# Eps through the Square of the FFN's norms, h1 by halves of the experts, and a new order of all engines

## The chip, the cores and the metric

The kernel runs on one Trainium2 chip, on all 8 cores, each with its own 32 of the 256 images and no exchange between cores. The metric is the device time in microseconds of the slowest core; lower is better. The kernel before took 298.99 us, the median of three runs (298.19 to 300.65).

A core has a tensor engine (PE), a vector engine (DVE), a scalar engine (ACT), GpSimd (POOL) and a queue that issues transfers (SP). Each works through its own list of instructions in order; semaphores let one wait for another.

## The reference

```python
x = x + conv_attn(groupnorm(x))            # 7x7 window attention, 16 heads, 49 tokens per image
t = tokens(x)
t = t + attn(ln_t(t))                      # causal attention over 49 tokens, one head of 256
t = t + ffn(ln_t(t))                       # 4 experts, the top 2 by a gate

def _layernorm(x, g, b):                   # in the FFN, after W1 and after W2 of each expert
    m = jnp.mean(x, axis=-1, keepdims=True)
    v = jnp.mean(jnp.square(x - m), axis=-1, keepdims=True)
    return (x - m) * jax.lax.rsqrt(v + 1e-5) * g + b

def expert(w1, bb1, gg1, bbe1, w2, bb2, gg2, bbe2):
    h = jax.nn.relu(_layernorm(xf @ w1 + bb1, gg1, bbe1))
    return _layernorm(h @ w2 + bb2, gg2, bbe2)
```

## The kernel before, in words

A core has 1568 tokens of 256 features. The stages A (group norm, qkv), B (window attention, first layer norm) and C (second attention) go over 4 blocks of 8 images (392 tokens). The stages D (layer norm, gate, W1) and E (W2, weighting by the gate) go over 5 blocks of the FFN: four of 384 tokens, that is 3 tiles of 128, and a tail of 32 tokens in one tile. The second attention writes its result to DRAM and the FFN reads it back, since the blocks differ.

The weights of W1, W2, b1 and b2 are centred at the start, so that every product already has mean zero over its 256 features, and the variance is the mean of the squares alone.

In an FFN block, `h1` multiplies one tile of tokens by the W1 of two experts (one bank of 512 columns, six matmuls in split precision). `h1_sq` on ACT squares the two halves of the bank and sums them into `h1_ss`; `h1_var` on DVE makes `ss / 256 + eps`; `h1_rstd` on POOL raises it to -0.5; `h1_scale` on ACT multiplies the bank by it into `h_tok`. `turn_h` on PE transposes `h_tok` by 128 features of all tiles of the block (8 steps `turn_h:b:k`, k = 0 to 3 for the experts 0 and 1, 4 to 7 for 2 and 3), `h_out` on ACT applies g1, be1 and the ReLU, `z` on PE multiplies by W2. Then `z_sq` (ACT), `z_var` (DVE), `z_rstd` (POOL), `combine` (DVE, times the gate's weight and g2 into `tmp`) and `gather` (POOL, adds `tmp` to `acc`). In the profile all `rsqrt` are one line, L1737, told apart by their names (`h_r`, `z_r`, `ln_r`).

The index of a step `h1:b:i` is 2 x tile + half of the experts; `z:b:i` is already half x tiles + tile. `turn_h` waits for all of the block's `h1_scale`.

Products go to a ring of six PSUM banks (`IN_RING`): a step takes the bank of the sixth step before it in the ring, and waits (`take`) until that one has been read. The scores of the window attention have two banks of their own (`s_ps`).

What each engine does in what order comes from one table, `SCHEDULE`: each entry is `step:block:index`, and every engine runs the entries of its own steps in the table's order. The ring's banks follow from the same table.

Of the kernel before, what the change touches and what calls it, by code (L numbers as in the profile page):

```python
# [125 lines left out]
project:0:1 probs_out:0:7 gn_center:1:0 attend:0:2 attend:0:3 out_hi:0:2 ln1_shift:0:0 b1_center:0:0 load_xf:2:0
out_hi:0:3 w1_sums:0:0 ln1_norm:0:0 gn_scale:1:0 turn_xn1:0:0 out_lo:0:2 b1_off:0:0 qkv:1:0 out_lo:0:3 residual:0:1
qkv:1:1 w2_center:0:0 zero_ffn:0:0 gn_square:2:0 b1_shift:0:0 xn1_out:0:0 qkv:1:2 w2_center:0:1 q_out:1:0 w2_off:0:0
q_out:1:1 gn_sums:2:0 qkv:1:3 ln1_rstd:0:1 k_out:1:0 xn1_lo:0:0 gn_stat:2:0 b2_off:0:0 project:0:2 project:0:3
k_out:1:1 ln1_shift:0:1 residual:0:2 w1_sums:0:1 residual:0:3 ln1_rstd:0:2 ln1_norm:0:1 gate_bias:0:0 scores:1:0  # L130
ln1_shift:0:2 gn_moments:2:0 ln1_norm:0:2 ln1_rstd:0:3 b2_hi:0:0 v:1:0 add_rpb:1:0 gn_rstd:2:0 row_max:1:0 scores:1:1
gn_center:2:0 v:1:1 add_rpb:1:1 load_xf:3:0 shift:1:0 load_xt:1:0 row_max:1:1 exp:1:0 scores:1:2 gn_scale:2:0
v_place:1:0 turn_xn1:0:1 w2_center:0:2 shift:1:1 turn_xn1:0:2 qkv:2:0 xn1_out:0:1 ln1_shift:0:3 b1_shift:0:1
ln1_norm:0:3 add_rpb:1:2 w2_off:0:1 xn1_out:0:2 qkv:2:1 gn_square:3:0 xn1_lo:0:1 sum_probs:1:0 v_place:1:1 scores:1:3
w1_bias:0:0 exp:1:1 turn_xn1:0:3 qkv:2:2 q_out:2:0 sum_probs:1:1 scale_probs:1:0 q_out:2:1 xn1_out:0:3 qkv:2:3
k_out:2:0 xn1_lo:0:2 xn1_lo:0:3 row_max:1:2 u:0:0 add_rpb:1:3 shift:1:2 u:0:1 u_out:0:0 row_max:1:3 v1:0:0 u_out:0:1
b2_lo:0:0 k_out:2:1 gn_sums:3:0 shift:1:3 score1:0:0 turn_probs:1:0 scale_probs:1:1 mask1:0:0 turn_probs:1:1
# [1796 lines left out]
```

## Time and profile before

| what | us |
|---|---|
| median of 3 runs | 298.99 |
| profiled execution, its own time | 298.95 |
| its span, slowest core (core 2) | 297.2 |
| spans of the 8 cores | 293.5 to 297.2 |
| PE busy | 259.6 (87%) |
| DVE busy | 200.3 (67%) |
| ACT busy | 197.1 (66%) |
| POOL busy | 193.3 (65%) |

The busy time is the sum of the intervals in which an engine has an instruction; waits on semaphores are not in it. The profiled execution lies 1.75 us over its span and 0.04 us below the median of the runs. A stretch is written as A:B, in microseconds from the start of the span.

### The profile page before, as it was taken

Reading aid. Unit: us, or ns where it says so; the run is one execution under the profiler, and the core shown is the slowest. Engines: PE = TensorE matmul, PEld = TensorE weight load, DVE = VectorE, ACT = ScalarE, POOL = GpSimd, SP = SyncE. Lnnn points to the kernel's source line nnn. Section 1 sums busy time; section 2 is a strip of 40 time slices with the busy share of each in tenths; the row PEclk is TensorE's granted clock in tenths of the full one; section 3 lists DMA queues with packets and bytes.
Section 4 is the critical chain, followed back from the end, with each engine's and each line's share of the span. In section 5 each row is a group of like instructions: output and inputs, shape, how many; then the busy total and the mean of one; then the engine's idle time right before and its main releaser. Section 6 shows DMA issues by size and latency. Waiting matters only on the chain.

```text
span 297.2 us, 6795 instructions; the slowest of 8 cores (293.5 to 297.2 us)
## 1 busy us (share of the span) xinstructions
PE 259.6 (87%) x2238; PEld 211.9 (71%) x2238; DVE 200.3 (67%) x554; ACT 197.1 (66%) x540; POOL 193.3 (65%) x204
## 2 busy tenths in 40 slices
PE   0396959999979989999999999999998799969980
PEld 0253848465767856978888988899886688768760
DVE  3316798999998798999863664576757265461553
ACT  3082375476972979588889968659558854886640
POOL 6317588747677837887967148834877428843785
PEclk9996786999997999999999999999999799979996
DMA  6996000204000011101400000301110100010001
GB/s 163 260 318 189 0 0 3 57 1 110 0 2 3 2 55 56 55 3 36 127 3 0 3 2 1 107 2 53 55 57 0 53 7 1 1 53 2 0 0 60
DMA packets 11998, 14.15 MB, mean 48 GB/s; under 512 B 1386, under 2 KB 11096, under 8 KB 11964
## 3 DMA queue, kind: packets, MB, share of 16 engines
q1 hardware_dynamic: 11964, 13.72, 16.2%
q8 instruction: 18, 0.29, 0.4%
q14 instruction: 16, 0.13, 0.1%
HBM read 10.51 MB, written 3.21 MB: 46 GB/s over the span
## 4 chain that ended last, share of the span: by engine, by line
PE 64%; DVE 14%; issue 8%; POOL 7%; ACT 3%; DMA 1%; POOLq 0%; DVEq 0%; ACTq 0%
PE ring_ps L1002 12%; PE ring_ps L720 6%; PE ring_ps L721 6%; PE ring_ps L722 6%; PE ring_ps L985 5%; PE ring_ps L835 4%; PE s_ps L822 4%; PE ring_ps L790 4%; PE ring_ps L804 4%; POOL acc L1888 3%; PE ring_ps L946 2%; POOL h_r L1737 2%; PE ring_ps L850 2%; PE ring_ps L996 2%; PE ring_ps L923 1%
## 5 line engine op out<-in xcount | busy, mean ns | idle before, releaser
L1002 PE MATMUL ring_ps<-w,h 128*128 128x256 f32 x208 | 49.2, 379 | 0.5 <-ACT h L1262 0.5
L1002 PEld LDWEIGHTS ring_ps<-w,h 128*128 128x128 f32 x208 | 39.4, 190 | 6.2 <-ACT h L1262 0.8
L1888 POOL TENSOR_TENSOR acc<-acc,tmp 128x256 f32<-128x256 f32 x52 | 37.9, 729 | 8.4 <-issue 1.4
L1830 POOL TENSOR_TENSOR prob<-prob,rden 128x784 f32<-128x784 f32 x16 | 25.4, 1589 | 13.3 <-DVE rden L1497 13.1
L1823 POOL TENSOR_TENSOR logit<-logit,lmax 128x784 f32<-128x784 f32 x16 | 26.6, 1665 | 8.0 <-DVE lmax L1488 8.0
L1273 ACT ACTIVATE z_sq_out<-ring_ps 128x256 bf16<-128x256 f32 x52 | 19.5, 384 | 16.8 <-PE ring_ps L1002 16.7
L790 PE MATMUL ring_ps<-xn,wqkv 128*128 128x392 f32 x64 | 24.6, 527 | 6.9 <-DVE xn L1466 6.4
L1737 POOL TENSOR_TENSOR h_r<-h_vpe,minus_half 128x2 f32<-128x2 f32 x26 | 18.0, 698 | 17.3 <-DVE h_vpe L1682 17.2
L1234 ACT ACTIVATE h_sq_out<-ring_ps 128x256 bf16<-128x256 f32 x52 | 19.5, 385 | 11.3 <-PE ring_ps L722 11.1
L1737 POOL TENSOR_TENSOR z_r<-z_vpe,minus_half 128x2 f32<-128x2 f32 x26 | 18.2, 701 | 10.9 <-DVE z_vpe L1699 10.3
L1716 DVE SCALAR_TENSOR_TENSOR tmp<-ring_ps,z_s,g 128x256 f32<-128x256 f32 x52 | 23.1, 480 | 3.1 <-POOL acc L1888 1.9
L1737 POOL TENSOR_TENSOR ln_r<-ln_vpe,minus_half 98x1 f32<-98x1 f32 (+2 forms) x21 | 12.8, 609 | 18.8 <-DVE ln_vpe L1527 18.3
L1262 ACT ACTIVATE h<-ring_ps,be,g 128x384 f32<-128x384 f32 (+1 forms) x40 | 22.2, 632 | 2.1 <-PE ring_ps L985 2.1
L790 PEld LDWEIGHTS ring_ps<-xn,wqkv 128*128 128x128 f32 x64 | 12.2, 202 | 15.9 <-DVE xn L1466 5.1
L1125 ACT ACTIVATE prob_t<-ring_ps 128x512 f32<-128x512 f32 x32 | 18.5, 599 | 7.3 <-PE ring_ps L835 7.2
L1699 DVE TENSOR_SCALAR z_vpe<-z_ss 128x2 f32<-128x2 f32 x26 | 6.5, 251 | 23.8 <-ACT z_sq_out L1273 23.7
L720 PE MATMUL ring_ps<-w_hi,xe_h 128*128 128x512 f32 x52 | 22.2, 428 | 0.0
L1248 ACT ACTIVATE h_tok<-ring_ps,h_r 128x256 f32<-128x256 f32 x52 | 20.8, 487 | 1.0 <-POOL h_r L1737 0.9
L822 PE MATMUL s_ps<-k_sb,q_sb 64*64 64x196 f32 x256 | 16.2, 374 | 5.2 <-DVE logit L1477 4.3
L721 PE MATMUL ring_ps<-w_lo,xe_h 128*128 128x512 f32 x52 | 20.5, 395 | 0.0
L722 PE MATMUL ring_ps<-w_hi,xe_l 128*128 128x512 f32 x52 | 20.5, 394 | 0.0
L835 PE MATMUL ring_ps<-ident,prob 128*128 128x128 f32 x128 | 19.5, 295 | 1.0 <-POOL prob L1830 0.9
(187 smaller groups left out, 738.7 us busy)
## 6 DMA issues: line engine op xcount, KB each, us to landing
xf<-in_x_feat SPq DMA_DIRECT2D x4, 392.0 KB, 4.0
xb<-in_x_tok SPq DMA_DIRECT2D x4, 392.0 KB
t_scratch<-t SPq DMA_DIRECT2D x4, 392.0 KB
t_in<-t_scratch SPq DMA_DIRECT2D x4, 384.0 KB, 3.2
out<-acc SPq DMA_DIRECT2D x4, 384.0 KB, 2.7
h_tok<-in_w SPq DMA_DIRECT2D x1, 1024.0 KB, 11.9
w<-in_w SPq DMA_DIRECT2D x1, 1024.0 KB, 9.2
wqkv<-in_wqkv_t SPq DMA_DIRECT2D x1, 768.0 KB, 6.7
```

Source lines behind the costliest of these rows:

```text
L720: pe.matmul(to, w_hi(c), x_hi(c), start=(c == 0 and not begun), stop=False)
L721: pe.matmul(to, w_hi(c), x_lo(c), start=False, stop=False)
L722: mm = pe.matmul(to, w_lo(c), x_hi(c), start=False, stop=(c == CC - 1))
L790: mm = pe.matmul(to[:, 0:BT], wqkv[:, c, o * P:(o + 1) * P], xn[:, c, :], start=(c == 0), stop=(c == CC - 1))
L822: mm = pe.matmul(s_ps[HALF * ab:HALF * (ab + 1), r, c * QV * N:(c + 1) * QV * N], q_sb[HALF * r:HALF * (r + 1), c, i * N:i * N + HALF], k_ ...
L835: mm = pe.transpose(to[:, j * P:(j + 1) * P], prob[:, p % 2, heads, :].rearrange("p h n -> p (h n)"), ident[:, :])
L1002: mm = pe.matmul(to[:, e * C:(e + 1) * C], h[:, row, tok], w2[:, row, :], start=False, stop=(e == 1 and c == CC - 1))
L1716: dve.scalar_tensor_tensor(out=tmp[:, n % SLOTS, :], in0=bank(s, "z", i)[:, e * C:(e + 1) * C], scalar=z_s[:, i, e:e + 1], in1=g2[:, 2 * h ...
L1737: return pool.tensor_tensor(to, of, minus_half[0:of.shape[0], 0:n], ALU.pow)
L1823: pool.tensor_tensor(logit[:, p % 2, :, :], logit[:, p % 2, :, :], lmax[:, p % 2, :].unsqueeze(2).to_broadcast([P, HEADS, N]), ALU.subtrac ...
L1830: pool.tensor_tensor(prob[:, p % 2, :, 0:N], prob[:, p % 2, :, 0:N], rden[:, p % 2, :].unsqueeze(2).to_broadcast([P, HEADS, N]), ALU.mult) ...
L1888: pool.tensor_tensor(mine, mine, tmp[:, n % SLOTS, :], ALU.add).then_inc(combined.sem, 1)
```

## The change

Three things. The constant `eps` is no longer added on DVE: `h1_sq` and `z_sq` now compute `Square(x / 16 + sqrt(eps / 256))`, with `sqrt(eps / 256)` in a one-column tile `root_eps` that POOL fills at the start. Summed over 256 features with mean zero this is the mean of the squares plus eps, and `h1_rstd` and `z_rstd` read the sums directly. The steps `h1_var` and `z_var` are gone. The steps `h1:b:i` are now numbered half x tiles + tile, so all tiles of the first two experts come first, and `turn_h` waits only for the half of `h1_scale` that it reads. And the table `SCHEDULE` is a new one in its entirety, for all five engines.

```diff
 SCHEDULE = """
...
-combine:4:1 gather:4:0 gather:4:1 store_out:4:0
+gather:3:4 h_out:4:7 z_sq:4:0 combine:3:5 gather:3:5 be2_sum:4:0 z_sq:4:1 acc_start:4:0 z_rstd:4:0 store_out:3:0
+combine:4:0 z_rstd:4:1 gather:4:0 combine:4:1 gather:4:1 store_out:4:0
...
+        root_eps = sb("root_eps", [P, 1])
...
                 def h1(s, i):
-                    t, half = i // 2, i % 2
+                    half, t = divmod(i, s.tiles())
...
                 def turn_h(s, k):
                     to = take(s, "turn_h", k)
-                    pe.wait_ge(h1_scaled.sem, h1_scaled.at(s, 2 * s.tiles("E"), 1))
+                    pe.wait_ge(h1_scaled.sem, h1_scaled.at(s, s.tiles("E") * (k // HC + 1), 1))
...
                 def h1_sq(s, i):
                     act.wait_ge(h1_ready.sem, h1_ready.at(s, i + 1))
-                    if h1_vpe_ready.due(s, i + 1, 1):
-                        act.wait_ge(h1_vpe_ready.sem, h1_vpe_ready.at(s, i + 1, 1))
+                    if h1_r_ready.due(s, i + 1, 1):
+                        act.wait_ge(h1_r_ready.sem, h1_r_ready.at(s, i + 1, 1))
...
                         last = act.activation(h1_sq_out[:, e, :], bank(s, "h1", i)[:, e * C:(e + 1) * C], ACT.Square,
-                                              accum_out=h1_ss[:, i, e:e + 1])
+                                              bias=root_eps[:, 0:1], scale=C ** -0.5, accum_out=h1_ss[:, i, e:e + 1])
...
                 def z_sq(s, i):
...
-                                              scale=C ** -0.5, accum_out=z_ss[:, i, e:e + 1])
+                                              bias=root_eps[:, 0:1], scale=C ** -0.5, accum_out=z_ss[:, i, e:e + 1])
...
-                def h1_var(s, i):
-
-                    dve.wait_ge(h1_squared.sem, h1_squared.at(s, i + 1))
-                    dve.tensor_scalar(h1_vpe[:, i, :], h1_ss[:, i, :], 1.0 / C, EPS, ALU.mult,
-                                      ALU.add).then_inc(h1_vpe_ready.sem, 1)
...
-                def z_var(s, i):
...
-                    dve.tensor_scalar(z_vpe[:, i, :], z_ss[:, i, :], EPS, None, ALU.add).then_inc(z_vpe_ready.sem, 1)
...
+                pool.memset(root_eps[:, :], (EPS / C) ** 0.5).then_inc(zeroed, 1)
...
                 def h1_rstd(s, i):
-                    pool.wait_ge(h1_vpe_ready.sem, h1_vpe_ready.at(s, i + 1))
+                    pool.wait_ge(h1_squared.sem, h1_squared.at(s, i + 1))
...
                 def z_rstd(s, i):
-                    pool.wait_ge(z_vpe_ready.sem, z_vpe_ready.at(s, i + 1))
+                    pool.wait_ge(z_squared.sem, z_squared.at(s, i + 1))
```

`h1_scale` gets the same new numbering as `h1`.

Three places of the new order. The first is the list of PE where it goes from the W1 products of FFN block 3 to the transposes of its `h_tok`. L720 to L722 (L712 to L714 in the changed file) with `w_hi,xe_h` are `h1`; `ident,xe` is `turn_xf`, `g_rows` is `turn_g`, `be,g_t` is `be2_sum`, `gw` is `gate`, `ident,h_tok` is `turn_h` with three matmuls for each step, `b_rows` and `w,h` are `z`. Before:

```order
L720 MATMUL ring_ps<-w_hi,xe_h 128x512
L721 MATMUL ring_ps<-w_lo,xe_h 128x512
L722 MATMUL ring_ps<-w_hi,xe_l 128x512
L933 MATMUL ring_ps<-ident,xe 128x128
L967 MATMUL ring_ps<-ident,g_rows 96x128 x3
L933 MATMUL ring_ps<-ident,xe 128x128
L977 MATMUL ring_ps<-be,g_t 128x256 x2
L946 MATMUL ring_ps<-gw,xe_h 128x8
L946 MATMUL ring_ps<-gw,xe_l 128x8
L946 MATMUL ring_ps<-gw,xe_h 128x8
L946 MATMUL ring_ps<-gw,xe_l 128x8
L985 MATMUL ring_ps<-ident,h_tok 128x128 x24
```

And now:

```order
L712 MATMUL ring_ps<-w_hi,xe_h 128x512
L713 MATMUL ring_ps<-w_lo,xe_h 128x512
L714 MATMUL ring_ps<-w_hi,xe_l 128x512
L988 MATMUL ring_ps<-b_rows,ones_rows 128x512
L994 MATMUL ring_ps<-w,h 128x256 x4
L969 MATMUL ring_ps<-be,g_t 128x256
L988 MATMUL ring_ps<-b_rows,ones_rows 128x512
L994 MATMUL ring_ps<-w,h 128x256 x4
L977 MATMUL ring_ps<-ident,h_tok 128x128 x3
L988 MATMUL ring_ps<-b_rows,ones_rows 128x512
L994 MATMUL ring_ps<-w,h 128x256 x4
L977 MATMUL ring_ps<-ident,h_tok 128x128 x3
```

Before, the last of six `h1` steps was followed by small steps and then by all 24 transposes. Now the third `h1` step (the end of the first half) is followed by two `z` steps of the block before, then by the transposes of one step, another `z` and another `turn_h`.

The second place is the list of PE at the last probabilities of window-attention block 3 (`ident,prob` is `turn_probs`). Before:

```order
L868 MATMUL ring_ps<-ident,xn 128x98 x2
L835 MATMUL ring_ps<-ident,prob 128x128 x4
L850 MATMUL ring_ps<-prob_t,v_pairs 32x49 x16
L835 MATMUL ring_ps<-ident,prob 128x128 x4
L720 MATMUL ring_ps<-w_hi,xe_h 128x512
L721 MATMUL ring_ps<-w_lo,xe_h 128x512
L722 MATMUL ring_ps<-w_hi,xe_l 128x512
```

And now (the piece at the second pair of images of the same block, two pairs earlier):

```order
L977 MATMUL ring_ps<-ident,h_tok 128x128 x3
L827 MATMUL ring_ps<-ident,prob 128x128 x4
L969 MATMUL ring_ps<-be,g_t 128x256 x2
L977 MATMUL ring_ps<-ident,h_tok 128x128 x6
L925 MATMUL ring_ps<-ident,xe 128x128 x3
L977 MATMUL ring_ps<-ident,h_tok 128x128 x3
L988 MATMUL ring_ps<-b_rows,ones_rows 128x512
L994 MATMUL ring_ps<-w,h 128x256 x4
L988 MATMUL ring_ps<-b_rows,ones_rows 128x512
L994 MATMUL ring_ps<-w,h 128x256 x4
L827 MATMUL ring_ps<-ident,prob 128x128 x4
```

Ahead of the last `turn_probs` of the window attention stood 4 `h1` steps and no `turn_h` or `z`; now 10 `h1`, 9 `turn_h` and 5 `z` steps stand ahead of it.

The third place is the list of DVE in the same stretch (`pden`, `rden`: `sum_probs`; `z_s`, `tmp`: `combine`). Before:

```order
L1493 TENSOR_REDUCE pden<-prob 128x16
L1497 RECIPROCAL rden<-pden 128x16
L1535 TENSOR_SCALAR ln_b<-ln_mv,ln_r 98x1
L1516 TENSOR_TENSOR t<-ring_ps,xb 98x256
L1519 BN_STATS ln_bn<-t 98x6
```

And now:

```order
L1491 TENSOR_REDUCE pden<-prob 128x16
L1495 RECIPROCAL rden<-pden 128x16
L1695 TENSOR_TENSOR z_s<-z_r,g_w 128x2
L1701 SCALAR_TENSOR_TENSOR tmp<-ring_ps,z_s,g 128x256 x2
L1695 TENSOR_TENSOR z_s<-z_r,g_w 128x2
L1701 SCALAR_TENSOR_TENSOR tmp<-ring_ps,z_s,g 128x256 x2
L1684 TENSOR_TENSOR acc<-ring_ps,acc 128x256
L1491 TENSOR_REDUCE pden<-prob 128x16
```

The `combine` steps of FFN block 0, which read and so free the banks of `z`, stood behind all of the softmax; now they stand between its steps.

## Rows read from the trace of the kernel before

**Rows 1.** The page's first line.

```profile
span 297.2 us, 6795 instructions; the slowest of 8 cores (293.5 to 297.2 us)
```

**Rows 2.** Windows of core 2: stretch, length, busy us of each engine, PE's granted clock.

```profile
22.00:37.00 15.00, 11.98 (x120) 8.86 (x122) 10.29 (x15) 4.62 (x8) 9.91 (x7) 0.67 0.32 100
37.00:60.00 23.00, 18.72 (x221) 14.05 (x217) 21.33 (x44) 13.67 (x27) 18.33 (x14) 0.85 0.08 20
60.00:105.00 45.00, 41.52 (x538) 32.45 (x538) 41.75 (x79) 32.58 (x64) 31.37 (x20) 0.96 0.08 20
105.00:135.00 30.00, 28.56 (x352) 22.48 (x352) 27.76 (x66) 23.24 (x50) 22.36 (x17) 1.00 0.14 42
135.00:225.00 90.00, 89.94 (x695) 78.56 (x694) 58.92 (x202) 68.20 (x218) 58.50 (x69) 1.00 0.12 37
225.00:240.00 15.00, 11.96 (x75) 10.61 (x75) 7.28 (x43) 13.02 (x38) 7.51 (x9) 0.89 0.09 29
240.00:255.00 15.00, 15.00 (x69) 12.73 (x68) 8.28 (x34) 8.43 (x37) 9.37 (x14) 1.00 0.00 1
255.00:270.00 15.00, 12.65 (x65) 10.89 (x64) 6.70 (x28) 12.67 (x41) 8.74 (x13) 0.89 0.09 28
```

**Rows 3.** Waits of PE in 225:297: line, releaser, us in total, times, longest.

```profile
PE ring_ps L933 <- ACT h_tok L1248: 1.6, 2, 1.2
PE ring_ps L967 <- ACT h_tok L1248: 1.6, 1, 1.6
```

**Rows 4.** Timeline: start, us, engine, line, operation, idle before it; PE, ACT, POOL around 230.

```profile
228.48 0.39 PE L722 MATMUL ring_ps<-w_hi,xe_l 128*128 128x512 f32 x1
...
233.29 3.10 PE L985 MATMUL ring_ps<-ident,h_tok 128*128 128x128 f32 x15 [1.02 <-ACT h_tok L1248]
...
229.84 3.30 ACT L1248 ACTIVATE h_tok<-ring_ps,h_r 128x256 f32<-128x256 f32 x8
...
228.16 2.03 POOL L1737 TENSOR_TENSOR h_r<-h_vpe,minus_half 128x2 f32<-128x2 f32 x3 [1.23 <-DVE h_vpe L1682]
...
231.57 0.70 POOL L1737 TENSOR_TENSOR h_r<-h_vpe,minus_half 128x2 f32<-128x2 f32 x1 [1.39 <-DVE h_vpe L1682]
```

**Rows 5.** Timeline of PE in 240:255: starts of two z steps in a row.

```profile
244.39 0.59 PE L996 MATMUL ring_ps<-b_rows,ones_rows 128*128 128x512 f32 x1
...
246.35 0.58 PE L996 MATMUL ring_ps<-b_rows,ones_rows 128*128 128x512 f32 x1
```

**Rows 6.** Groups of instructions: busy us in total, mean ns of one, idle before.

```profile
L1248 ACT ACTIVATE h_tok<-ring_ps,h_r 128x256 f32<-128x256 f32 x52 | 20.8, 487 | 1.0 <-POOL h_r L1737 0.9
...
L1234 ACT ACTIVATE h_sq_out<-ring_ps 128x256 bf16<-128x256 f32 x52 | 19.5, 385 | 11.3 <-PE ring_ps L722 11.1
...
L1699 DVE TENSOR_SCALAR z_vpe<-z_ss 128x2 f32<-128x2 f32 x26 | 6.5, 251 | 23.8 <-ACT z_sq_out L1273 23.7
...
L1682 DVE TENSOR_SCALAR h_vpe<-h_ss 128x2 f32<-128x2 f32 x26 | 5.2, 205 | 13.5 <-ACT h_sq_out L1234 13.4
...
L1079 ACT ACTIVATE q_sb<-ring_ps,q_b 128x392 f32<-128x392 f32 x8 | 4.5, 585 | 6.5 <-PE ring_ps L790 6.5
...
L1166 ACT ACTIVATE u_sb<-ring_ps 128x392 f32<-128x392 f32 x8 | 4.0, 538 | 1.1 <-PE ring_ps L722 1.1
```

**Rows 7.** Timeline of DVE and POOL in 290:298, the last steps.

```profile
290.33 0.17 DVE L1699 TENSOR_SCALAR z_vpe<-z_ss 128x2 f32<-128x2 f32 x1 [1.90 <-ACT z_sq_out L1273]
...
290.57 0.69 POOL L1737 TENSOR_TENSOR z_r<-z_vpe,minus_half 128x2 f32<-128x2 f32 x1 [0.65 <-DVE z_vpe L1699]
...
291.39 0.41 DVE L1692 TENSOR_TENSOR acc<-ring_ps,acc 128x256 f32<-128x256 f32 x1
...
291.88 1.59 POOL L1888 TENSOR_TENSOR acc<-acc,tmp 128x256 f32<-128x256 f32 x2 [0.61 <-DVE acc L1692]
```

**Rows 8.** Timeline of SP: the issue of W1's load and of block 1's x.

```profile
7.87 3.85 SPq L660 DMA_DIRECT2D h_tok<-in_w  x1
...
15.05 0.47 SPq L667 DMA_DIRECT2D xf<-in_x_feat  x1
```

More of the change, by code:

```diff
@@ new lines @@
+gate_weights:0:0 h1:0:5 gate_exp:0:0 z_sq:0:0 base:1:0 u:2:1 h1_sq:0:5 z_rstd:0:0 v1:2:0 u_out:2:0 u_out:2:1
+h1_rstd:0:5 combine:0:0 scale_probs:3:1 h1_scale:0:5 turn_g:0:0 row_max:3:3 turn_xf:1:0 score1:2:0 v1_out:2:0
+xf_hi:1:0 residual_bias:3:0 g_out:0:0 xf_lo:1:0 turn_h:0:4 mask1:2:0 turn_probs:3:2 h_out:0:4 be2_sum:0:0 turn_h:0:5
+probs_out:3:2 acc_start:0:0 turn_h:0:6 shift1:2:0 h_out:0:5 turn_xf:1:1 turn_h:0:7 h_out:0:6 shift:3:2 z:0:1
+gather:0:0 exp:3:2 z:0:2 exp1:2:0 xf_hi:1:1 shift:3:3 z_sq:0:1 xf_lo:1:1 sum_probs:3:2 turn_probs:3:3 z_sq:0:2
@@ new lines @@
+z_rstd:0:1 turn_p1:2:0 h1:1:0 combine:0:1 h_out:0:7 z_rstd:0:2 probs_out:3:3 scale_probs:3:2 combine:0:2 h1:1:1
+p1_out:2:0 h1_sq:1:0 gather:0:1 h1:1:2 h1_sq:1:1 h1_rstd:1:0 be2_sum:0:1 z:0:3 h1_sq:1:2 acc_start:0:1 h1_rstd:1:1
+exp:3:3 gather:0:2 h1_scale:1:0 sum_probs:3:3 z:0:4 h1_scale:1:1 h1_rstd:1:2 z_sq:0:3 h1:1:3 z_sq:0:4 z_rstd:0:3
+combine:0:3 h1_scale:1:2 z_rstd:0:4 v:3:1 h1_sq:1:3 gather:0:3 combine:0:4 turn_h:1:0 v_place:3:1 h1_rstd:1:3
+turn_probs:3:4 sum1:2:0 turn_probs:3:5 scale_probs:3:3 h1_scale:1:3 attend:3:0 attend:3:1 out_hi:3:0 h_out:1:0
@@ new lines @@
+gather:0:4 out_lo:3:0 v1:2:1 probs_out:3:4 probs_out:3:5 turn_probs:3:6 v1_out:2:1 turn_probs:3:7 out_hi:3:1
+project:3:0 probs_out:3:6 out_lo:3:1 probs_out:3:7 project:3:1 turn_h:1:1 attend:3:2 attend:3:3 out_hi:3:2 gate:1:0
+out_hi:3:3 out_lo:3:2 h_out:1:1 residual:3:0 project:3:2 residual:3:1 ln1_rstd:3:0 z:0:5 gate_copy:1:0 ln1_rstd:3:1
+ln1_shift:3:0 out_lo:3:3 residual:3:2 project:3:3 z_sq:0:5 turn_h:1:2 ln1_shift:3:1 residual:3:3 turn_h:1:3
+ln1_norm:3:0 z_rstd:0:5 attend1:2:0 ln1_norm:3:1 ln1_rstd:3:2 combine:0:5 h_out:1:2 attend1:2:1 ln1_rstd:3:3
@@ L237 @@
     **{n: "D" for n in "load_t2 ln2_stats ln2_rstd ln2_shift ln2_norm turn_xf xf_hi xf_lo gate gate_copy gate_exp "
-       "gate_weights turn_g g_out be2_sum base acc_start h1 h1_sq h1_var h1_rstd h1_scale".split()},
-    **{n: "E" for n in "turn_h h_out z z_sq z_var z_rstd combine gather".split()},
+       "gate_weights turn_g g_out be2_sum base acc_start h1 h1_sq h1_rstd h1_scale".split()},
+    **{n: "E" for n in "turn_h h_out z z_sq z_rstd combine gather".split()},
     "store_out": "F",
@@ L628, in build @@
         LOADED = {loaded: 16 * len(parts) for loaded, parts in LOADS}
-        ZEROED = {name: n + 1 for n, name in enumerate("ident rpb minus_half causal earlier q_sb".split())}
+        ZEROED = {name: n + 1 for n, name in enumerate("ident rpb minus_half root_eps causal earlier q_sb".split())}
         def per_image(ap):
```

212 lines of the change are left out of this document (94 added, 118 removed).

## The prediction

> **What bounds the kernel now.** The profiled execution took 298.95 us over a span of 297.2 us [rows 1], 0.04 us under the median of the runs, so a sum against it can be read against 298.99 as well. I read the windows by stage first, then PE's waits, then the timelines at the two places where PE stood still, then the groups for the prices.
>
> The windows [rows 2] show PE as the engine that is always nearest to full. In 135:225 it is busy for 89.94 of 90 us, and there nothing but less PE work can help. What can be won lies in three other places. From 37 to 135 PE is idle for 4.28 + 3.48 + 1.44 = 9.2 us, and in the same 98 us DVE is busy for 21.33 + 41.75 + 27.76 = 90.8 us: it is the softmax and norm work of DVE that paces this stage. In 225:240 and 255:270 PE is idle for 3.04 and 2.35 us, with DVE at half load. And the end of the kernel is a chain behind the last matmul.
>
> Idle time of PE costs twice. Where it sat idle its granted clock in the windows falls: 0.85 in 37:60, 0.96 in 60:105, 0.89 in both late stretches, against 1.00 in 135:225 [rows 2]; the levels are 1.2 and 2.4 GHz, and the part missing from 1.00, times the busy time, is about what the lower level cost. That is 2.8 + 1.7 = 4.5 us in 37:135 and 1.3 + 1.4 = 2.7 us in the late two.
>
> Why PE stops late: it waits for `h_tok` from ACT, once before each of the small steps that hold a ring bank of an `h1` [rows 3], and then for the transposes. After the last `h1` of block 2 at 228.48 the first transpose starts at 233.29 [rows 4]. Between them three powers on POOL (2.03 us), another at 231.57, and eight scalings in a row on ACT (3.30 us). The transposes wait for all six `h1` of the block, and PE's list has almost nothing else there.
>
> **The change part by part.**
>
> *Late stretches.* Lost there now: 3.04 + 2.35 idle + 2.7 of clock = 8.1 us. With the halves, a transpose of experts 0 and 1 needs the chain of the third `h1` alone: two Squares of 0.385, a power of 0.7 (2.03 for three), two scalings of 0.49 [rows 4, 6], about 2.5 us, under 3 with the hand-overs. In the new order two `z` steps stand between that `h1` and the first transpose; a `z` step is 1.96 us, from 244.39 to 246.35 [rows 5], so the cover is 3.9 us. If that cover were gone, the wait would be under 3 us for each block, as now. I take 7.0 of the 8.1; the ends are 0 and -8.1.
>
> *37 to 135.* Ahead of the last `turn_probs` now stand 5 more `z` and 9 more `turn_h` (and 6 more `h1`). The `z` are 5 x 1.96 = 9.8 us, the transposes 9 x 0.62 = 5.6 us (3.10 for 15 matmuls, three each) [rows 4, 5]. So over 15 us of PE work that ran where PE was full is at hand where DVE paces. Lost there: 9.2 + 4.5 = 13.7 us. But FFN steps come into PE's list only after the first blocks of attention; 37:60, with 4.28 + 2.8 = 7.1 of the loss, has none. Of the other 6.6 I take 3.5, of the 7.1 only 0.5: -4.0 in all. The ends are 0 (DVE goes on pacing) and -13.7.
>
> *DVE's operations removed.* 26 x 0.251 + 26 x 0.205 = 11.9 us [rows 6]. Nearly all of it lay from 135 on, where DVE had 58.9 of 90 us, and 7.28 and 6.70 of 15 [rows 2]: as busy time it is worth nothing, hidden under PE's work. As one hand-over less in each chain it is in the first item.
>
> *ACT's Square with a bias from a tile.* 104 Squares. The trace has no Square with one, so the price is bounded: q_sb, which reads its bias from a tile, takes 585 ns where u_sb, a plain copy of the same 392 columns, takes 538: 47 ns, 4.9 us in all. h_tok, which reads its scale from a tile, takes 487 where the Square of the same 256 columns takes 385: 102 ns, 10.6 us in all [rows 6]. I take 47, since that row differs by the same operand. ACT has 13.0 and 12.7 of 15 us in the late stretches and 68 of 90 before [rows 2], so most is hidden under PE, and about a fifth falls on the path: +1.0. The ends are 0 and +5 (half of 10.6).
> The Trainium skill, "ScalarE: Activation LUTs", section "What ACT_TABLE_LOAD costs", says that each operand read through a pointer adds about 93 ns. By that it would be 9.7 us of ACT, +2.0 on the path and 291.8 in all, an estimate from that page; h_tok's row speaks for it, q_sb's against.
>
> *The end.* The last power starts at 290.57 and ends at 291.26, but POOL's additions start at 291.88, since `acc_start` on DVE at 291.39 comes from the last, late matmul of the gate [rows 7]. Now ACT's `g_out` of the tail is ahead of the last `h_out` steps and `acc_start` ahead of the last two `combine`: -0.6. `z_vpe` from 290.33 to 290.57 goes, two Squares get longer: -0.1. The four additions stay. Ends -0.8 and +0.5.
>
> *SP and the start.* The load of block 1's x, issued at 15.05, moves ahead of W1's, issued at 7.87 [rows 8]; it waits for DVE's centring of block 0, and W1's load behind it starts some 1 to 2 us later. The first reader of W1 on DVE comes behind the softmax of two pairs, which hides it. Zero, with ends of -2 and +2 for the reordered start. `root_eps` is one tiny fill: nothing.
>
> *New waits.* A `z` gives its ring bank back with its `combine` on DVE, and five `z` with their `combine` now stand in the stage where DVE is 93% busy. I book 0.5 us for each, +2.5. The trace has no such case; the ends are 0 and the rival below.
>
> Sum: -7.0 - 4.0 + 0 + 1.0 - 0.7 + 0 + 2.5 = -8.2, and 298.95 - 8.2 = **290.8 us**.
>
> **The rivals.**
>
> 1. *DVE still paces 37:135.* For it: 93% busy, and `combine` is added to its list there. Then the early gain is absent: -4.2, 294.8 us.
>
> 2. *ACT becomes the pace in the late stretches.* For it: 87% and 84% busy there and up to 10.6 us more. With its upper end, +5 in place of +1, it is also 294.8 us. Against: the halves spread ACT's scalings, eight in a row now. The page's 93 ns points this way.
>
> 3. *The ring turns over slower than before, and the kernel gets slower.* The place: PE at the `z` of blocks 0 and 1, where a bank held by a `z` waits for a `combine` behind softmax reductions on DVE, and every later step in the ring, attention's too, waits with it. 11 such `z`, 1.0 us each, and 2.7 for two more falls of the clock as in the late stretches; no early gain: -7.0 - 0.7 + 11 + 2.7 = +6.0, 305 us. It decides from (7.7 - 2.7) / 11 = 0.45 us for each on. For it: DVE's load, three `tmp` slots, in-order lists. Against: in 135:225, where attention and FFN already interleave, PE is full.
>
> 4. *The stop only moves.* The waits for half the experts are shorter, but there are two of them in a block, and the powers share POOL with the additions in one list. Late and early gains are both eaten: 298.5 us. For it: POOL's idle times of 1.23 and 1.39 us before single powers [rows 4] show a chain with hand-overs. Against: the `z` steps that now stand between.
>
> 5. *The new order fills nearly everything*: another 7 us from 37:135, 284 us.
>
> **How the numbers follow.** The forecast 0.43, rival 1 0.15, rival 2 0.06, rival 3 0.18, rival 4 0.13, rival 5 0.05. About 1% is what a measurement of this kernel can tell from no change: 296.0 and 302.0 us. The forecast's own terms give 286 to 295. Of rivals 1 and 2, near 296, a third is within 1%. Faster: 0.43 + 0.14 + 0.05 = 0.62; within 1%: 0.13 + 0.07 = 0.20; slower: 0.18. The range is 285 to 301: it holds the forecast with its bounds, rivals 1, 2 and 4, and leaves out most of rivals 3 and 5.
>
> **What would show it.** The late item: the two stretches of 15 us near 225 and 255 with PE over 14.5 us busy and a clock of 1.00, and no wait of PE for `h_tok` over 0.5 us. The early item: in 60:135 PE idle under 3 us and the `z` of block 0 running while DVE still does softmax. ACT: the Square's mean at 430 ns (47 more) or at 480 to 490. The end: POOL's additions directly behind the last power. Rival 3 would show as waits of PE for `tmp` in the middle of the trace. Wrong from the start it would be if PE's stalls sat before 37 us, where I book nothing.

## The result and the profile after

The changed kernel takes 314.06 us, median of four runs (313.17 to 315.43), against 299.82 us of the kernel before beside it: a ratio of 1.048, interval 1.041 to 1.055. I had forecast 290.8. The change is 4.8% slower, and the time lies outside my range. An execution in which one die (four of the cores) ran at a lower clock than the other is left out of every time below.

The page of the profiled execution (315.43 us, slowest core 0):

```profile
span 313.5 us, 6722 instructions; the slowest of 8 cores (307.9 to 313.5 us)
...
PE 264.3 (84%) x2238; PEld 214.6 (68%) x2238; DVE 213.5 (68%) x502; ACT 207.7 (66%) x540; POOL 192.3 (61%) x205
```

The span is 16.3 us longer than before [rows 1]. PE's idle time grew from 37.6 to 49.2 us (span less busy), 11.6 of it; the other 4.7 us are busy time of PE. DVE's busy time went up by 13.2 us, from 200.3, although 52 operations worth 11.7 us were taken from it. That is the first thing to explain.

The windows tell where (stretch, length, busy us of PE, PE's loads, DVE, ACT, POOL, then PE's granted clock):

```profile
37.00:60.00 23.00, 18.31 (x192) 13.70 (x196) 22.66 (x31) 12.90 (x24) 16.38 (x9) 0.93 0.06 19
60.00:120.00 60.00, 50.29 (x570) 39.82 (x563) 54.68 (x110) 33.60 (x72) 36.26 (x26) 0.87 0.11 35
120.00:180.00 60.00, 52.72 (x512) 42.90 (x512) 47.64 (x106) 46.22 (x110) 39.33 (x33) 0.90 0.07 21
180.00:225.00 45.00, 44.41 (x400) 38.75 (x400) 25.66 (x81) 32.59 (x96) 24.99 (x32) 0.97 0.10 26
225.00:240.00 15.00, 15.00 (x106) 13.71 (x105) 8.74 (x25) 11.86 (x37) 8.36 (x12) 1.00 0.02 7
...
255.00:270.00 15.00, 14.26 (x74) 11.85 (x73) 6.17 (x21) 12.91 (x43) 11.56 (x15) 1.00 0.09 29
```

The late stretches are as forecast: PE has 15.00 and 14.26 us at a clock of 1.00, where it had 11.96 and 12.65 at 0.89 [rows 2]. The loss is ahead of 180 us. The same windows of before:

```profile
60.00:120.00 60.00, 55.97 (x626) 42.50 (x627) 55.37 (x110) 45.58 (x91) 40.87 (x27) 0.97 0.10 29
120.00:180.00 60.00, 59.06 (x707) 51.65 (x706) 44.70 (x141) 48.73 (x133) 40.29 (x39) 1.00 0.10 29
```

PE had 55.97 us at 0.97 and 59.06 at 1.00; now it has 50.29 at 0.87 and 52.72 at 0.90.

Waits of PE after (line, releaser, us in total, times, longest):

```profile
PE ring_ps L782 <- DVE xn L1464: 7.7, 2, 4.9
PE ring_ps L772 <- DVE gn_stats L1433: 6.2, 1, 6.2
PE ring_ps L959 <- DVE g_rows L1673: 3.7, 1, 3.7
PE ring_ps L915 <- DVE xe_l L1613: 3.6, 1, 3.6
PE ring_ps L827 <- POOL prob L1816: 3.3, 2, 2.2
```

The first two stand at the start in both kernels, but for 2.7 us of the first, which fall in 60:120. The waits for `g_rows` and `xe_l` are new. What DVE did ahead of the latter (timeline: start, us, engine, line, operation; DVE, then POOL):

```profile
134.20 0.25 DVE L1495 RECIPROCAL rden<-pden 128x16 f32<-128x16 f32 x1
...
134.78 0.67 DVE L1343 TENSOR_REDUCE g_eq<-w 128x2 f32<-128x512 f32 x1
135.49 3.81 DVE L1345 TENSOR_SCALAR g_eq<-g_eq 128x2 f32<-128x2 f32 x1
139.21 0.54 DVE L1613 SCALAR_TENSOR_TENSOR xe_l<-ring_ps,xe_h 128x384 fp32r<-128x384 f32 x1
...
133.67 2.37 POOL L1786 TENSOR_TENSOR w_lo<-h_tok,w_hi 128x1024 fp32r<-128x1024 f32 x1
136.00 1.80 POOL L1848 TENSOR_TENSOR acc<-xe,t_in 128x768 f32<-128x768 f32 x1
137.76 1.52 POOL L1816 TENSOR_TENSOR prob<-prob,rden 128x784 f32<-128x784 f32 x1
```

A product of two columns takes 3.81 us, where the same form takes 0.17 at 53.90. It starts beside the first of three operations of POOL in a row and ends at 139.30, 0.02 us after the last of them. The split of `xe` that PE waits for stands right behind it. Ahead of `g_rows` it is the same, in the gate's steps:

```profile
170.30 0.21 DVE L1653 TENSOR_TENSOR g_eq<-g_eq,earlier 128x48 f32<-128x48 f32 x1
170.54 1.73 DVE L1656 TENSOR_TENSOR g_gt<-g_gt,g_eq 128x48 f32<-128x48 f32 x1
172.31 0.20 DVE L1659 TENSOR_REDUCE g_rank<-g_gt 128x12 f32<-128x48 f32 x1
...
173.58 1.48 DVE L1672 CAST g_rows<-g_w 128x24 fp32r<-128x24 f32 x1
175.09 2.26 DVE L1673 TENSOR_TENSOR g_rows<-g_w,g_rows 128x12 fp32r<-128x12 f32 x1
...
170.38 1.84 POOL L1848 TENSOR_TENSOR acc<-xe,t_in 128x768 f32<-128x768 f32 x1 [3.85 <-ACT xe L1198]
...
173.52 1.52 POOL L1816 TENSOR_TENSOR prob<-prob,rden 128x784 f32<-128x784 f32 x1
174.99 2.34 POOL L1801 TENSOR_TENSOR xb<-xb,proj_b 98x1024 f32<-98x1024 f32 x1
...
177.50 0.85 PE L959 MATMUL ring_ps<-ident,g_rows 128*96 128x128 f32 x3 [3.69 <-DVE g_rows L1673]
```

Each of these three long rows of DVE began up to 0.16 us after an operation of POOL and ends within 0.05 us of its end: 172.27 and 172.22, 175.06 and 175.04, 177.35 and 177.33. All of them have their operands in SBUF alone, but not every such operation is held: the RECIPROCAL at 134.20 takes 0.25 us beside `w_lo`. A reduction keeps its duration beside POOL: the 0.67 us at 134.78 lie wholly beside `w_lo`, and it takes 0.67 at 53.20 with POOL idle. So does the split of `xe` at 134.37, which reads PSUM, with 0.49.

I counted this over the trace: each DVE operation against the shortest of the same form in any of the traces. Over 0.9 us longer than that are 4 operations before (5.1 us together) and 15 after (25.8 us). Each of the 15 runs beside an operation of POOL of 768 columns or more. Eleven end within 0.1 us after one; the other four have 784 or 1024 columns themselves and end 0.8 to 1.1 us after one. Of every operation's excess, all that is over 0.15 us comes to 13.7 us before and 32.3 after, 18.6 more: 10.4 of it between 37 and 120 us of the span and 7.1 between 120 and 180. The deletion of the 52 operations alone, in the old order (below), takes 6.9 us off DVE's busy time (200.3 to 193.4), so 13.2 + 6.9 = 20.1 us have to be explained, and this is 18.6 of them.

The Trainium skill, "SBUF — State Buffer", section "Who interferes with whom", says that DVE and GpSimd (POOL) share one pair of ports, that an operation of DVE with two inputs in SBUF contends with one of GpSimd that reads SBUF, that a copy, cast or `tensor_scalar` in its two-port modes contends too, that the first to issue keeps the pair for its whole instruction while the other is fully blocked, and that `tensor_reduce` never contends on trn2. The rows above agree in this: the TENSOR_SCALAR, the CAST and two TENSOR_TENSOR are held, and the TENSOR_REDUCE of 0.67 us beside `w_lo` is not. That issue decides is not what the row at 135.49 shows: DVE was at the product from 135.49 on, and POOL's operations of 136.00 and 137.76 went ahead of it. There the measurement decides.

### The profile page after: what moved, and what is told of

Same layout as the page of the kernel before. It is cut to its first block and busy times, and to the rows that moved or that the text cites. A ratio compares the mean times of both kernels' runs of the same rounds, so it can differ in the third digit from the quotient of the medians.

```text
span 313.5 us, 6722 instructions; the slowest of 8 cores (307.9 to 313.5 us)
## 1 busy us (share of the span) xinstructions
PE 264.3 (84%) x2238; PEld 214.6 (68%) x2238; DVE 213.5 (68%) x502; ACT 207.7 (66%) x540; POOL 192.3 (61%) x205
## 5 line engine op out<-in xcount | busy, mean ns | idle before, releaser
L994 PE MATMUL ring_ps<-w,h 128*128 128x256 f32 x208 | 49.2, 379 | 0.3 <-ACT h L1257 0.3
L1809 POOL TENSOR_TENSOR logit<-logit,lmax 128x784 f32<-128x784 f32 x16 | 24.9, 1564 | 20.2 <-DVE lmax L1486 20.0
L782 PE MATMUL ring_ps<-xn,wqkv 128*128 128x392 f32 x64 | 26.0, 558 | 7.7 <-DVE xn L1464 7.7
L1271 ACT ACTIVATE z_sq_out<-ring_ps,root_eps 128x256 bf16<-128x256 f32 x52 | 24.2, 473 | 12.4 <-PE ring_ps L994 11.9
L1229 ACT ACTIVATE h_sq_out<-ring_ps,root_eps 128x256 bf16<-128x256 f32 x52 | 24.4, 484 | 7.3 <-PE ring_ps L714 6.9
L1722 POOL TENSOR_TENSOR h_r<-h_ss,minus_half 128x2 f32<-128x2 f32 x26 | 18.2, 703 | 18.0 <-ACT h_sq_out L1229 17.9
L1722 POOL TENSOR_TENSOR z_r<-z_ss,minus_half 128x2 f32<-128x2 f32 x26 | 18.2, 701 | 15.3 <-ACT z_sq_out L1271 15.1
L1257 ACT ACTIVATE h<-ring_ps,be,g 128x384 f32<-128x384 f32 (+1 forms) x40 | 23.7, 636 | 4.6 <-PE ring_ps L977 3.0
L782 PEld LDWEIGHTS ring_ps<-xn,wqkv 128*128 128x128 f32 x64 | 13.3, 217 | 16.8 <-issue 6.5
L712 PE MATMUL ring_ps<-w_hi,xe_h 128*128 128x512 f32 x52 | 23.3, 448 | 0.2 <-DVE tmp L1701 0.2
L1695 DVE TENSOR_TENSOR z_s<-z_r,g_w 128x2 f32<-128x2 f32 x26 | 9.9, 380 | 19.4 <-POOL z_r L1722 18.8
L1722 POOL TENSOR_TENSOR ln_r<-ln_vpe,minus_half 98x1 f32<-98x1 f32 (+2 forms) x21 | 13.5, 644 | 15.5 <-DVE ln_vpe L1525 14.5
L714 PE MATMUL ring_ps<-w_hi,xe_l 128*128 128x512 f32 x52 | 21.1, 406 | 0.0
L827 PEld LDWEIGHTS ring_ps<-ident,prob 128*128 128x128 f32 x128 | 15.7, 151 | 7.6 <-issue 4.6
```

The lines of the kernel that those rows point to most:

```text
L712: pe.matmul(to, w_hi(c), x_hi(c), start=(c == 0 and not begun), stop=False)
L782: mm = pe.matmul(to[:, 0:BT], wqkv[:, c, o * P:(o + 1) * P], xn[:, c, :], start=(c == 0), stop=(c == CC - 1))
L827: mm = pe.transpose(to[:, j * P:(j + 1) * P], prob[:, p % 2, heads, :].rearrange("p h n -> p (h n)"), ident[:, :])
L994: mm = pe.matmul(to[:, e * C:(e + 1) * C], h[:, row, tok], w2[:, row, :], start=False, stop=(e == 1 and c == CC - 1))
L1229: last = act.activation(h1_sq_out[:, e, :], bank(s, "h1", i)[:, e * C:(e + 1) * C], ACT.Square, bias=root_eps[:, 0:1], scale=C ** -0.5, ac ...
L1257: act.activation(h[:, k, 0:w], bank(s, "turn_h", k)[:, 0:w], ACT.Relu, bias=be1[:, k:k + 1], scale=g1[:, k:k + 1]).then_inc(h_relued.sem, 1)
```

## The experiments

Theory A: the edits of the code cost the time, by ACT's longer Square. Theory B: the new order costs it; B1, where operations of DVE on SBUF fall beside POOL's; B2, elsewhere, the stretch being only a mark. Theory C: ring banks held by early `z` (rival 3). All ratios stand against the kernel before on the same chip, where it took 299.3 to 300.2 us. The groups of runs are from different chips, so a difference of times between groups is good to about 1 us.

### The edits without the order, and the order without one edit

The first takes the changed code with the table of before, from which the 52 entries `h1_var` and `z_var` are deleted. The second takes the code of before with this alone (the first edit in `h1` and in `h1_scale`):

```diff
-                    t, half = i // 2, i % 2
+                    half, t = divmod(i, s.tiles())
...
-                    pe.wait_ge(h1_scaled.sem, h1_scaled.at(s, 2 * s.tiles("E"), 1))
+                    pe.wait_ge(h1_scaled.sem, h1_scaled.at(s, s.tiles("E") * (k // HC + 1), 1))
```

The third is the second with the new table, and `h1_var`, `z_var` ahead of each `h1_rstd`, `z_rstd`.

> The order of the kernel before, with both edits of the code (eps in ACT's Square, h1 by halves of the experts). Theory A (the edits cost the time: 104 Squares at 92 ns more are 9.6 us of ACT): 305 to 309 us, and the change alone explains most of its 14 us. Theory B (the new order costs it, the edits little): 299 to 303 us, Square at 473 to 484 ns as in the changed kernel, DVE busy some 12 us less than before. Theory C (the ring banks held by early z): as B, since no z is early here.

> The order of the kernel before, with the halves alone; eps stays on DVE and the Square has no bias from a tile. Both theories: within 1% of before, 298 to 302 us, since turn_h stands behind all six scalings in this order; Square at 385 ns. Theory A puts it 5 us or more under the run with both edits, theory B 0 to 3 us.

> The new order with the halves, and eps back on DVE: h1_var and z_var stand right ahead of the powers they feed, and the Square is the old one. Theory A: 304 to 307 us, the pointer was most of the loss. Theory B: 311 to 316 us, as the changed kernel or a little slower, since 52 small operations come back to a DVE that paces the part before 180 us.

Measured: 299.87 us (ratio 0.999, 0.995 to 1.003) with both edits, 298.99 (0.997, 0.994 to 1.001) with the halves, and 322.26 (1.077, 1.072 to 1.083) for the new order with eps on DVE. So Theory A falls: the edits change nothing in the old order, and the new order loses with eps on ACT and on DVE. Here are ACT's Squares with the tile and without, in the first and the second (busy us, mean ns | idle before):

```profile
L1271 ACT ACTIVATE z_sq_out<-ring_ps,root_eps 128x256 bf16<-128x256 f32 x52 | 24.3, 477 | 15.4 <-PE ring_ps L994 15.1
```

```profile
L1273 ACT ACTIVATE z_sq_out<-ring_ps 128x256 bf16<-128x256 f32 x52 | 19.5, 384 | 16.9 <-PE ring_ps L1002 16.8
```

The pointer costs 93 ns, 9.7 us of ACT over 104 Squares. The two kernels differ by 0.9 us (299.87 less 298.99), with the 52 operations of DVE gone as well, and that is within what the runs can tell from nothing.

The third run missed its 311 to 316. It is 8.2 us slower than the changed kernel (322.26 less 314.06): the net of 52 small operations back on DVE and of shorter Squares on ACT. Its waits of PE show where that goes:

```profile
PE ring_ps L967 <- DVE tmp L1716: 2.5, 2, 1.9
...
PE ring_ps L977 <- DVE tmp L1716: 1.7, 1, 1.7
...
PE ring_ps L905 <- DVE tmp L1716: 1.2, 1, 1.2
PE ring_ps L868 <- DVE tmp L1716: 1.2, 1, 1.2
```

With two smaller lines, PE waits 8.5 us here for `tmp`, that is for a `combine` that gives back a bank of `z`; in the changed kernel it is 0.8. So rival 3 of the prediction describes this run, in which `z_var` and `h1_var` stand in the chain ahead of `combine`, and not the changed kernel.

### Old order ahead, new order behind

> Both edits; the list of the kernel before up to the step ahead of scores:3:0 (about 110 us into the span), then the steps that are left in their new order. Theory B with its loss before 110 us (idle of PE there 9 us more than before, and the clock): 299 to 303 us. Theory B with the loss evenly spread to 180 us: 305 to 309 us. Theory C (ring banks held by early z, which all lie behind the cut): 309 to 314 us. Theory A: as the changed kernel.

> Both edits; the first 750 entries of the list of the kernel before (to about 215 us, ahead of the first h1 of block 2), then what is left in the new order. If the late gain of the halves is real once it stands alone: 292 to 296 us, PE over 14.5 of 15 us in the two stretches where before it lost 3.0 and 2.4 us. If the halves only move the stop: 298 to 301 us.

These tables are the first 367 and the first 750 entries of the old one (without the two removed steps), then the others in their new order. The cut at 110 us took 307.89 us (1.029, 1.024 to 1.033), the number of a loss evenly spread. But two stops stand out among PE's waits in 120:180:

```profile
PE ring_ps L925 <- ACT xe L1198: 4.9, 1, 4.9
PE ring_ps L959 <- DVE g_rows L1673: 3.7, 1, 3.7
```

Together they are 8.6 us. The second is the gate's wait of the changed kernel again; the first is the seam's own. They are not the whole loss: the kernel is 8.0 us over the old order with both edits although it has the gain of the late part (5.7 us, next), so some 13.7 us are lost ahead of that (307.89 less 294.14). The rest is not taken apart here. With the early `z` all there and no long wait for a ring bank of theirs, Theory C (309 to 314) has nothing for it.

The cut at 215 us took 294.14 us (0.980, 0.972 to 0.989), 5.7 less than the edits alone in the old order. So the gain of the late part is real.

```profile
255.00:270.00 15.00, 14.59 (x85) 12.24 (x84) 9.24 (x44) 13.66 (x46) 7.97 (x12) 1.00 0.08 28
```

PE has 14.59 us in 255:270, against 12.65 [rows 2]. In 225:240 it has only 13.09, though at a clock of 1.00: there I had expected over 14.5.

### Four entries moved

The main test of B1. In the new table three entries of POOL and one of DVE are moved, and no instruction is added, removed or changed:

```diff
-... w2_off:0:3 ... base:1:0 ... scale_probs:3:1 ... residual_bias:3:0 ... shift1:2:0 ...
+... w2_off:0:3 residual_bias:3:0 ... scale_probs:3:1 ... shift1:2:0 base:1:0 ...
-... xf_lo:0:0 w2_center:0:2 ... t2:1:1 ...
+... xf_lo:0:0 ... t2:1:1 w2_center:0:2 ...
-... residual_bias:1:0 ... gn_moments:3:0 ... scale_probs:1:3 ...
+... gn_moments:3:0 ... scale_probs:1:3 residual_bias:1:0 ...
```

> The changed kernel with four entries of the order moved and nothing else: on POOL residual_bias of block 3 ahead of base of block 1 and base behind shift1 (both ran beside DVE's gate steps, where 128x12 to 128x48 operations took 1.5 to 2.3 us each), residual_bias of block 1 behind scale_probs of its last pair (it ran beside gn_moments: 2.14 and 1.44 us), on DVE w2_center of expert 2 behind t2 (its 128x2 multiplication took 3.81 us beside three POOL operations). Theory B1 (the new order costs its time where DVE's operations on SBUF alone fall beside POOL's and are held until these end): the waits of PE for g_rows (3.7 us) and at attend1 (3.6 us) go, 304 to 308 us, 6 to 10 less than the changed kernel. Theory B2 (the stretched operations are only a mark, PE's waits have other causes): 312 to 315 us. Theory C (ring banks): 312 to 315 us.

> The changed kernel with two entries of POOL moved: residual_bias of block 3 ahead of base of block 1, and base behind shift1, away from the gate steps of DVE. Theory B1: PE's wait of 3.7 us for g_rows goes: 309 to 311 us. Theory B2: 313 to 315 us.

> The changed kernel with one entry moved: w2_center of expert 2 on DVE, from ahead of xf_lo to behind t2, away from POOL's w_lo, base and scale_probs. DVE's work is the same, 0.3 us of it stands elsewhere. Theory B1: PE's wait of 3.6 us at attend1 goes and the clock behind it does not fall (0.77 in 135:150): 308 to 311 us, 3 to 6 less than the changed kernel. Theory B2 (only a mark): 313 to 315 us.

> The changed kernel with one entry of POOL moved: residual_bias of block 1 from ahead of gn_moments of block 3 to behind scale_probs of its last pair. Theory B1: gn_moments loses 2 to 3 us of stretch in the part that DVE paces: 310 to 313 us. By the sum of the four moves (12.5 us) less the two others it could be as much as 5 us. Theory B2: 313 to 315 us.

All four together: 301.60 us (1.006, 1.003 to 1.009), 12.5 us less than the changed kernel, where I expected 6 to 10. One by one: the gate's two entries 309.54 (1.030, 1.023 to 1.036), 4.5 less; residual_bias of block 1 alone 311.03 (1.034, 1.028 to 1.040), 3.0 less; w2_center alone 307.24 and 307.68, 6.6 less, where I expected 3 to 6 (two executions, so there is no interval). The sum of the three is 14.1 us.

The gate's steps in the run with the gate's two entries moved (DVE, then PE):

```profile
170.94 0.21 DVE L1656 TENSOR_TENSOR g_gt<-g_gt,g_eq 128x48 f32<-128x48 f32 x1
...
172.45 0.17 DVE L1672 CAST g_rows<-g_w 128x24 fp32r<-128x24 f32 x1
172.65 0.17 DVE L1673 TENSOR_TENSOR g_rows<-g_w,g_rows 128x12 fp32r<-128x12 f32 x1
...
172.97 0.51 PE L959 MATMUL ring_ps<-ident,g_rows 128*96 128x128 f32 x3
```

The same three instructions that took 1.73, 1.48 and 2.26 us take 0.21, 0.17 and 0.17, and PE does not wait for them. With all four moved PE has its work back and the clock with it:

```profile
120.00:180.00 60.00, 58.54 (x555) 48.00 (x554) 44.80 (x111) 51.27 (x133) 45.95 (x42) 1.00 0.08 22
```

58.54 us of 60 at 1.00, against 52.72 at 0.90. That is why a held instruction costs more than its own length. The window 135:150 in the changed kernel, and with w2_center alone moved:

```profile
135.00:150.00 15.00, 11.40 (x129) 8.25 (x128) 10.81 (x16) 9.45 (x24) 8.02 (x7) 0.77 0.18 54
```

```profile
135.00:150.00 15.00, 14.69 (x245) 11.85 (x244) 13.04 (x30) 14.32 (x37) 12.95 (x13) 1.00 0.18 56
```

PE's stop of 3.6 us for `xe_l` is gone, and so is the lower clock behind it: 0.23 of 11.40 us is 2.6 us, by an estimate, and 3.6 + 2.6 = 6.2 of the 6.6 us. The moved product is still held, but beside one operation of POOL and not three: it takes 1.35 us. B1 is shown for these places, B2 falls.

### The other way round, and the fastest order

If B1 holds, it must also hold in the old order, which has a held row of its own. In the trace of before a 128x16 product of `gn_moments` takes 2.17 us beside POOL's `xb`:

```profile
84.71 2.17 DVE L1445 TENSOR_TENSOR gn_m<-gn_mom 128x16 f32<-128x16 f32 x1
...
84.44 2.41 POOL L1815 TENSOR_TENSOR xb<-xb,proj_b 98x1024 f32<-98x1024 f32 x1
```

In the order cut at 215 us I moved that one entry of POOL, residual_bias of block 1, behind shift1.

> The mixed order that took 294.1 us (old to 215 us, new behind it), with residual_bias of block 1 on POOL moved behind shift1, so that the one operation of gn_moments that was held for 2.15 us at 84.35 runs alone. Theory B1, in the other kernel's order: 1 to 2 us less, 292 to 293.5 us. Theory B2: 294 us.

The row of `gn_moments` in the timeline after the move, and the window of 60:120:

```profile
85.15 0.17 DVE L1443 TENSOR_TENSOR gn_m<-gn_mom 128x16 f32<-128x16 f32 x1
```

```profile
60.00:120.00 60.00, 57.27 (x714) 43.51 (x714) 56.00 (x115) 46.50 (x93) 42.71 (x28) 1.00 0.12 35
```

2.15 us became 0.17, PE in 60:120 went from 55.98 to 57.27 us and the clock from 0.97 to 1.00. The time is 291.24 us (0.968, 0.963 to 0.974), 2.9 less: more than the 2.0 us that DVE won, and under my 292 to 293.5. It is faster than both kernels, 3.2% below the one before.

### The start, and what is left

> Both edits; the first 48 entries of the list of the kernel before (up to scores of pair 2), then what is left in the new order. The first scores stood 3.75 us later in the changed kernel. If the start is lost in full: 310 to 311 us, 3 to 4 less than the changed kernel. If DVE's load makes the later part wait anyway: 312 to 315 us. Theory B1 gives it about 1 us more, since residual_bias of block 0 goes back to the start, away from gn_scale (2.29 us).

> The start of the kernel before and the four moved entries together. If both losses are real and add: 300 to 305 us. If only the start is: 310 to 311 us.

> The four moved entries, and the first 120 entries in the order of the kernel before (to about 45 us), then the new order. Four moves alone gave 301.6 us, the mixed order with all of attention as before 294.1. If the rest of 7.5 us was lost in 37:60 (xn held for 2.29 us, waits for prob and o_l): 296 to 298 us. If it is lost behind 60 us, by the order itself: 300 to 303 us.

> The mixed order with its seam at about 110 us (308.5 us), with residual_bias of block 3 and base of block 1 moved away from the gate steps as before. Its 8.3 us over the kernel before were a wait of 3.7 us for g_rows and one of 4.9 us at the seam for xe. Theory B1: the first goes, 303.5 to 305.5 us, and the second, which a list cut in two makes, stays. Theory B2: 308 to 309 us.

> The four moves and a fifth: residual_bias of block 0 on POOL behind shift of pair 3, away from gn_scale of block 1 (xn, 2.29 us in 37:60). Theory B1: xn takes 1.5 us or less and the time falls by 0.5 to 1 us, to 300.5 to 301.5 us; since the prob ahead of it stays beside xn, no more than that.

The old start with the new rest took 318.19 us (1.059, 1.052 to 1.067), 4 us more and not less. Its timeline of DVE shows what my cut made:

```profile
35.15 0.97 DVE L1433 TENSOR_REDUCE gn_stats<-gn_buf 128x16 f32<-128x784 f32 x1 [5.14 <-ACT gn_buf L1062]
```

In the old start the load of block 1's x is issued late, at 18.60 here, and the new order has the sums of that block ahead of the second pair's softmax. The two don't fit, so this run does not answer its question, nor does the one with the moves (305.05 and 306.15 us, two executions), except that the moves gain some 12 us there too. The old order to 45 us with the moves took 305.23 us (1.018, 1.013 to 1.024), neither of its two answers; it has a seam as well, with DVE at 49.19 of 60 us in 60:120.

The order cut at 110 us, with the gate's entries moved, took 304.22 us (1.015, 1.010 to 1.020): 3.7 less than without, as B1 expected, and the seam's 4.9 us for `xe` stayed.

The fifth move took 301.29 us (1.005, 1.002 to 1.008), which is nothing against 301.60. The time lies in B1's range, but its row did not change: `xn` took 2.29 us beside `prob` alone. POOL's `xb` behind it was not what held it. I had misread one row: two operations of POOL overlap the 2.29 us, and only the first was in the way.

What stays open: 301.6 us with the four moves against 294.1 with the attention part in the old order. The windows put it in 60:120, where the kernel with the moves has PE at 51.37 us and a clock of 0.91, and the old order 55.97 at 0.97. DVE is nearly full there in both (54.53 and 55.37 us), and PE waits for `xn` 2.9 and for `xn_l` 2.6 us. Two readings are left, and no run here decides between them. One is that the new order gives DVE the wrong work first. The other is that the four moves left most of the held rows where they were. Ahead of 120 us the kernel with the moves still has 8 operations of DVE that are over 0.9 us too long, 11.6 us together, all beside POOL; the mixed order of 294.1 us has 3, with 4.1 us. Two rows of them, one behind the other:

```profile
78.71 2.50 DVE L1378 SCALAR_TENSOR_TENSOR h_tok<-h_tok 128x1024 f32<-128x1024 f32 x1
81.13 2.27 DVE L1464 TENSOR_TENSOR xn<-gn_buf,gn_r 128x784 f32<-128x784 f32 x1
```

The second writes the `xn` that PE waits for.

## Why the prediction was wrong

**The step that failed** is the pricing of the new order on DVE and POOL, in two places. I priced the order by PE's waits and took the duration of every operation as fixed, from the trace of before: "DVE's operations removed: 0", "37 to 135: -4.0". But the durations belong to the order. With POOL's operations elsewhere in time, DVE's excess over the shortest times rose from 13.7 to 32.3 us, 10.4 of the 18.6 more between 37 and 120 us, where I had written that DVE paces. Moving four entries away from such rows gave back 12.5 us. The trace of before had the sign: 4 rows of the same kind, the one at 84.71 among them. The ends of that term were 0 and -13.7; I gave no room for a loss there outside rival 3.

**37 to 135.** No gain: in 60:120 PE lost 5.7 us of busy time. And the `z` steps that I wanted to see there while DVE does softmax ran from 168.0 us on. They did stand ahead of the last `turn_probs`, as I counted, but the attention had moved to meet them: its last transposes of probabilities end at 205.7, against 160.2 before. I counted steps in the list and gave them the times of the other list. Rival 1 had it right that DVE still paces this stage, but it priced that as no gain, and it was a loss.

**Late stretches**, -7.0: right in mechanism, somewhat large in size. PE has 15.00 and 14.26 us, the clock is 1.00, and its waits for `h_tok` from 225 us on are 0.4 us in all. ACT does not become the pace (rival 2), and the stop does not only move (rival 4). With the end's -0.7 the forecast was 7.7 us; the mixed order shows 5.7 for both together.

**DVE's operations removed**, 0: right in the old order (299.87 against 298.99 us with them still there), wrong in the new, where they are worth 8.2 us, net of what the longer Squares cost: with them PE waits 8.5 us for `tmp`, without them 0.8.

**ACT's Square.** I took 47 ns from `q_sb`; it is 93. The row of `h_tok`, which I had as the other end at 102, was the nearer. The price that the Trainium skill gives in "ScalarE: Activation LUTs", section "What ACT_TABLE_LOAD costs", about 93 ns for each operand read through a pointer, is what the rows show. That the two kernels in the old order differ by 0.9 us, close to the +1.0, is luck: the price was half of the measured one, 0.9 of 9.7 us is about a tenth and not a fifth, and 0.9 us can't be told from nothing.

**The end**, -0.7: the way is right, the size is nearer to half. The last powers run until 308.02 and POOL's additions start at 308.26, 0.24 behind, where it was 0.62. From the end of the last power to the end of the span it is 5.5 us, and it was 5.9.

**SP and the start**, 0 with ends of 2: not settled. The first scores came at 26.46 on the profiled core, against 22.71, and at 23.11 on core 5 of the same execution, whose span is only 3.1 us shorter.

**New waits**, +2.5: PE's waits for `tmp` come to 0.8 us. Rival 3 had the right sign, 305 us, and for this kernel the wrong mechanism: the banks of `z` did not decide it, and did so only with eps back on DVE. None of the rivals had the price of a collision.

## What to carry to other kernels

Where two engines run beside each other, an order is not priced by the durations of another order. Before moving entries, look for rows that take many times what the same form takes elsewhere and ask what ended when they ended; then place the other engine's deferrable work (bias additions, preparation of weights, bases of accumulators) away from chains of small operations that a full engine waits for. Here moving four entries of a thousand was worth 12.5 us, and one entry 2.9 us in an order that had been thought done. In this trace the smallest operation lost the most: 3.81 us instead of 0.17, for 128x2.

## What the runs showed of the hardware

A 128x2 product on DVE took 3.81 us beside three operations of POOL in a row, without coming in between them. Yet `xn` (128x784), begun at 44.48, did get in behind the first operation of POOL beside it: it ended at 46.77, and POOL's `xb`, from 45.90, took 3.11 us, where its shortest is 2.34. What decides between the two I did not find.

POOL's small powers (0.70 us, 128x2) were not seen to hold anything: in 172.17 to 173.55, beside two of them, DVE's products of 128x12 take 0.17 us, as elsewhere. The 15 rows that were over 0.9 us too long were held by operations of 768 columns or more.

The blocking goes both ways. In the trace of before, POOL's softmax shift at 78.58 takes 1.50 us and the one at 80.47 takes 2.53, where DVE had started an operation of 1.22 us in SBUF at 80.42. It is 1.03 us longer, and 1.17 us of DVE's operation were left when it began.
